# Spreading the left scores of an attention layer: one transposition and a trip through memory for twelve transpositions

**Trace summary.** The page is one execution under the profiler, slowest core; times in us unless marked ns, Lnnn a source line. Parts: engine busy times, 40 slices in busy tenths (PEclk is TensorE's granted clock), DMA queues, the critical chain, the costliest instruction groups (busy, mean ns, idle before and its releaser), DMA issues.

```text
span 378.8 us, 7637 instructions
## 1 busy us (share of the span) xinstructions
PE 373.1 (99%) x2896; PEld 358.3 (95%) x2896; DVE 313.0 (83%) x636; ACT 265.1 (70%) x418; POOL 84.1 (22%) x92
## 2 busy tenths in 40 slices
PE   8999999999999999999999999999999999999996
PEld 4999999999999999999988989999999999999996
DVE  6985799997999799979799779878999976766762
ACT  6776988886968597858356667656567766666771
POOL 4730010010001005000103701011211222345563
PEclk9999999999999999999999999999999999999999
DMA  7972045533443344000070056444345532211001
GB/s 251 290 199 69 2 126 166 155 111 112 112 112 111 111 111 112 0 0 2 0 232 34 2 153 208 140 147 126 105 138 153 151 92 80 78 51 57 14 16 42
DMA packets 21542, 39.47 MB, mean 104 GB/s; under 512 B 2044, under 2 KB 8968, under 8 KB 21512
## 3 DMA queue, kind: packets, MB, share of 16 engines
q1 hardware_dynamic: 12768, 22.03, 18.9%
q0 software_dynamic: 8448, 16.78, 15.3%
q10 hardware_dynamic: 296, 0.27, 0.2%
HBM read 36.97 MB, written 2.10 MB: 103 GB/s over the span
## 4 chain that ended last, share of the span: by engine, by line
PE 95%; DVE 1%; issue 1%; DMA 1%; ACT 1%; SPq 0%
PE ps L316 17%; PE ps L1469 8%; PE ps L1354 8%; PE ps L1340 8%; PE ps L1339 8%; PE ps L1471 8%; PE ps L1356 8%; PE ps L1355 8%; PE ps L1470 8%; PE ps L1453 4%; PE ps L1268 2%; PE ps L1279 2%; PE ps L1276 2%; PE ps L1230 1%; PE ps L1201 1%
## 5 line engine op out<-in xcount | busy, mean ns | idle before, releaser
L1469 PE MATMUL ps<-s_hi,pt_hi 128*128 128x258 f32 x256 | 75.1, 293 | 0.0
L1354 PE MATMUL ps<-ab_hi,e_hi 128*128 128x258 f32 x256 | 72.4, 283 | 0.0
L1471 PE MATMUL ps<-s_hi,pt_lo 128*128 128x258 f32 x256 | 72.2, 282 | 0.0
L1355 PE MATMUL ps<-ab_lo,e_hi 128*128 128x256 f32 x256 | 72.1, 282 | 0.0
L1356 PE MATMUL ps<-ab_hi,e_lo 128*128 128x258 f32 x256 | 72.1, 281 | 0.0
L1470 PE MATMUL ps<-s_lo,pt_hi 128*128 128x256 f32 x256 | 72.0, 281 | 0.0
L461 POOL TENSOR_TENSOR pt_lo<-kept,pt_hi 128x512 fp32r<-128x512 f32 (+3 forms) x36 | 43.8, 1243 | 113.4 <-ACT pt_hi L699 113.4
L1339 PE MATMUL ps<-ab_hi,adj_ring 128*128 128x258 f32 x256 | 62.0, 282 | 0.0
L1340 PE MATMUL ps<-ab_lo,adj_ring 128*128 128x258 f32 x256 | 61.8, 282 | 0.0
L1356 PEld LDWEIGHTS ps<-ab_hi,e_lo 128*128 128x128 f32 x256 | 48.6, 190 | 0.0
L1470 PEld LDWEIGHTS ps<-s_lo,pt_hi 128*128 128x128 f32 x256 | 48.6, 190 | 0.0
(11 more groups left out here) (158 smaller groups left out, 824.9 us busy)
## 6 DMA issues: line engine op xcount, KB each, us to landing
adj_ring<-in_adj_t_dram POOLq DMA_DIRECT2D x16, 1024.0 KB, 5.5
mask<-in_adj_dram SPq DMA_DIRECT2D x10, 512.0 KB, 4.1
mask_t<-in_adj_t_dram SPq DMA_DIRECT2D x8, 512.0 KB, 3.7
out_dram<-o_sb SPq DMA_DIRECT2D x16, 128.0 KB, 1.7
x_sb<-in_x_dram SPq DMA_DIRECT2D x2, 512.0 KB, 6.1
mask_t<-in_adj_t_dram SPq DMA_DIRECT2D x2, 448.0 KB, 5.8
mask<-in_adj_dram SPq DMA_DIRECT2D x2, 448.0 KB, 6.7
mask_t<-in_adj_t_dram SPq DMA_DIRECT2D x2, 384.0 KB, 3.4
```

The costliest lines, as they stand in the source:

```text
L1354: nc.tensor.matmul(ps[:, t, 0:DX], hi, ab_hi[:, j, 0, 0:DX], start=(j == 0), stop=False)
L1355: nc.tensor.matmul(ps[:, t, 0:D], hi, ab_lo[:, j, 0, 0:D], start=False, stop=False)
L1469: nc.tensor.matmul(o[:, 0:DX], pt_hi[:, j, :], s_hi[:, j, :], start=(j == 0), stop=False)
L1471: last = nc.tensor.matmul(o[:, 0:DX], pt_lo[:, j, :], s_hi[:, j, :], start=False, stop=(j == NT - 1))
```

**Starting point.**

| what | before |
|---|---|
| median of 3 runs | 381.97 us (381.57 to 382.46) |
| profiled execution, its own time | 380.5 us |
| its span | 378.8 us |
| TensorE busy | 373.1 us (99%) |
| VectorE busy | 313.0 us (83%) |
| ScalarE busy | 265.1 us (70%) |
| GpSimd busy | 84.1 us (22%) |
| granted TensorE clock, as share of full | 1.0 |

**Reference program.**

```python
h = z @ W_sa
s_left = h @ a_sa[0, :256]
s_right = h @ a_sa[0, 256:]
scores = s_left[:, None] + s_right[None, :]
e = where(adj != 0, exp(-leaky_relu(scores, 0.01)), 0)
x_a = (e / (sum(e, axis=1) + 1e-5)) @ h
x_b = adj @ (z @ W_gcnb) + b_gcnb
x = x + sigmoid(gate_a * x_a + gate_b * x_b)
```

**Change tried.** The left scores of tiles 4 to 15 (12 columns) are turned by one TensorE transposition into 12 rows of 128. ScalarE copies these to SBUF, SyncE stores them to a scratch tensor in device memory (6 KB), waits for the store, and loads the scratch row back repeated on all 128 partitions into `sl_bc`. Block 0 is spread as before. ScalarE waits for the load ahead of the score sum for block 1, pair 0.

```diff
@@ sync engine
+            sp.wait_ge(sl_rows_ready, 1)
+            sp.dma_start(sl_dram.rearrange("(t p) -> t p", p=P), sl_rows[:, :]).then_inc(sl_stored, 16)
+            sp.wait_ge(sl_stored, 16)
+            sp.dma_start(sl_bc[:, GN:N], sl_dram.partition_broadcast(P)).then_inc(sl_spread, 16)
             sp.wait_ge(e_used, ER + NG * PAIRS)
@@ scalar engine
-            def left_scores(g):
-                act.wait_ge(sl_done, g + 1)
-                nc.scalar.copy(sl_bc[:, g * GN:(g + 1) * GN], ps[:, g, :]).then_inc(sl_ready, 1)
+            def left_scores():
+                act.wait_ge(sl_done, 1)
+                nc.scalar.copy(sl_bc[:, 0:GN], ps[:, 0, :]).then_inc(sl_ready, 1)
...
                         score_exp(b, p + 1)
+                        if first and p + 2 == PAIRS:
+                            act.wait_ge(sl_spread, 16)
                         score_sum(b, p + 2)
...
             score_exp(0, 0)
-            for g in range(1, NG):
-                left_scores(g)
+            act.wait_ge(sl_turned, 1)
+            nc.scalar.copy(sl_rows[:, :], ps[0:NT - GT, 1, 0:P]).then_inc(sl_rows_ready, 1)
             act.wait_ge(sr_ready, 2)
-            act.wait_ge(sl_ready, NG)
@@ tensor engine
-            def spread_left(g):
-
-                pe.wait_ge(sleft_ready, 1 if g == 0 else 2)
+            def spread_left():
+
+                pe.wait_ge(sleft_ready, 1)
                 for t in range(GT):
-                    last = nc.tensor.transpose(ps[:, g, t * P:(t + 1) * P],
-                                               s_left[:, g * GT + t:g * GT + t + 1].broadcast_to([P, P]), ident[:, :])
+                    last = nc.tensor.transpose(ps[:, 0, t * P:(t + 1) * P],
+                                               s_left[:, t:t + 1].broadcast_to([P, P]), ident[:, :])
                 last.then_inc(sl_done, 1)
+
+            def turn_left():
+
+                pe.wait_ge(sleft_ready, 2)
+                nc.tensor.transpose(ps[0:NT - GT, 1, 0:P], s_left[:, GT:NT], ident[:, :]).then_inc(sl_turned, 1)
...
             gcn_quarter(0, 0)
-            for g in range(1, NG):
-                spread_left(g)
+            turn_left()
             for q in range(1, 4):
                 gcn_quarter(0, q)
             pe.wait_ge(ab_ready, 2)
-            pe.wait_ge(sl_ready, NG)
+            pe.wait_ge(sl_ready, 1)
+            pe.wait_ge(sl_rows_ready, 1)
```

More of the change, by code:

```diff
@@ L87, in build_two_graph_blocks @@
             mv_block = sb("mv_block", [P, GT, 2], f32, l0)
+            sl_rows = sb("sl_rows", [NT - GT, P], f32, l0)
             e_sum = sb("e_sum", [P, GT], f32, l0)
@@ L167, in build_two_graph_blocks @@
         sl_done, sl_ready = sem("sl_done"), sem("sl_ready")
+        sl_turned, sl_rows_ready = sem("sl_turned"), sem("sl_rows_ready")
+        sl_stored, sl_spread = sem("sl_stored"), sem("sl_spread")
         sr_ready, gx_ready, ab_ready = sem("sr_ready"), sem("gx_ready"), sem("ab_ready")
@@ L206, in build_two_graph_blocks @@
         out_stored = [sem("out_stored0"), sem("out_stored1")]
+        sl_dram = nc.dram_tensor("sl_dram", [(NT - GT) * P], f32).ap()
         xg = x.rearrange("(g t p) d -> g p t d", t=GT, p=P)
@@ L557, in _ @@
                     centre_span(r + 5)
-            left_scores(0)
+            left_scores()
             def score_sum(b, p):
@@ L1326, in _ @@
                     transpose_span(r + 4)
-            spread_left(0)
+            spread_left()
             def gcn_quarter(b, q):
```

**Effect.** About level: a run takes 0.4% less time than it did.

| what | before | after |
|---|---|---|
| median of 9 runs | 381.97 us (380.73 to 382.71) | 380.60 us (379.51 to 381.17) |
| ratio after / before | | 0.996 (0.9942 to 0.9977) |
| profiled execution, its own time | 380.5 us | 380.6 us |
| its span | 378.8 us | 378.9 us |
| TensorE busy | 373.1 us, 2896 matmuls | 372.3 us, 2885 matmuls |

The kernel became faster by 1.37 us at the medians. With the ratio's interval that is 0.9 to 2.2 us. The two profiled executions differ by 0.1 us the other way, so the span of one profile can't be used as the result here; the trace has to be read by stretches.

What follows compares the result with a forecast made beforehand. The prediction took TensorE to bound the kernel, with 95% of the chain of waits. Its 1.1 us gain, with ScalarE's saving and the transfer off the path, gave 381.97 - 1.1 = 380.9 us, range 380.2 to 381.9.

Steps and rivals of the forecast that it cites:

- TensorE's stream has no gap, so what it doesn't issue comes off the end: Around the edited place at 39.30 to 40.53 us, TensorE runs without a gap; removed issue time shortens the kernel, absent new waits.
- 1.1 us gained, eleven at about 0.10 us: TensorE drops twelve transpositions, 1.23 us from 39.30 to 40.53, and keeps one of about 0.1 us: 1.1 us gained.
- ScalarE saves three copies, off the path, which keeps it ahead of an earlier TensorE: From 40.11 us ScalarE swaps 1.54 us of copies for one of 0.2; scores run 1.3 us earlier, exponentials stay ahead.
- The store and the load are hidden: 6 KB store and 768 KB load, from about 40.5 us, land near 48, perhaps 52; first read about 64, slack at least 12.
- The other side, about 383.5 us by crowded adjacency loads or a late landing: Load crowds block 1's adjacency loads or lands after 64 us, stalling ScalarE, then TensorE some 3 us; slower by over 0.2%: 0.05.

**Why the prediction was right.**

The main cause is that TensorE bounds the kernel and no longer issues eleven transpositions. Across the edited place its stream took 1.34 us before and 0.15 us after, 1.19 us less. With eleven unread transpositions put back alone, the changed kernel took 381.7 us (ratio to before 0.9991) instead of 380.6 (0.996). With 44 of them it took 385.4 us: 4.8 us more at the end for 4.8 us more at 45 us into the run. The forecast was 380.9 us, a gain of 1.1; the medians gave 380.6, a gain of 1.37.

- **TensorE's stream has no gap, so what it doesn't issue comes off the end.** Right. The shift arrived one for one within what the times resolve, at 1.2 us and at 4.8 us.
- **1.1 us gained, eleven at about 0.10 us.** Right, slightly small: 1.19 us, 0.109 us each. The forecast took the twelve from their first start to the start of the matmul behind them, 1.23 us. But the second matmul behind them comes 0.20 us after the first in place of 0.12, so that they cost about 1.31 us. The one left was forecast at about 0.1 us, and costs 0.11: its two neighbours and the next matmul start at 40.06, 40.21 and 40.41 us, 0.35 us for two steps that normally take 0.24.
- **ScalarE saves three copies, off the path, which keeps it ahead of an earlier TensorE.** Right with the change as made, and the second half of that sentence matters. With the three copies put back alone, TensorE stood 0.36 us at the first neighbour sum of block 1, as VectorE had read block 0's sums out of those banks only at 59.94 us, and the stretch up to the second layer took 179.59 us instead of 179.11. In the kernel before, that read ended at 59.69 and TensorE came at 60.63. As TensorE starts 0.14 us behind the read's end when it has to wait for it, 0.80 us of slack were left, less than the 1.19 us gained. So ScalarE's relief isn't a gain by itself, but by the traces about 0.5 of the 1.2 us would have been lost without it; the times (380.62 us with the copies back) don't resolve that. With VectorE's read moved one pair ahead the loss vanished (179.12 us), with the copies in place.
- **The store and the load are hidden.** Right. The load lands near 48.3 us (forecast near 48) and is read at 65.11 (forecast about 64, and later by the 0.9 us by which this profile's stream started later); the slack was 16.8 us where at least 12 were forecast. That the landing came out so close is partly luck: the store kept the load back by 2.94 us from issue to issue, where 1.7 us were assumed, the load took 4.1 us, where 5.5 were assumed, and the errors cancel. With both left out, and the scores of the later blocks read from block 0's, the kernel took 380.26 us with the same ratio of 0.996. The Trainium skill, page "DMA: Bandwidth & Descriptors", section "Anatomy of one DMA — SWDGE (gpsimd) path", says of transfers issued by GpSimd that the fixed cost is mostly the wait for the write to be confirmed, longest for a target in device memory. The store here is issued by SyncE; no run here separates such a wait from the rest of its 2.94 us.
- **The other side, about 383.5 us by crowded adjacency loads or a late landing.** It did not happen. The first four adjacency loads behind the trip land in 5.4 to 5.6 us, as before the change, and there is no new wait at either place in the trace.

The two first profiles have equal spans (378.8 and 378.9 us), although the medians differ by 1.37 us. Of the gain of 1.19 us, 0.90 us went into a later start of the stream (35.95 against 35.05 us at the first spreading) and 0.44 us into the last stretch, where a load of the transposed mask near 225 us landed in 5.7 instead of 4.9 us. The same is seen without the change: a second profile of the kernel before has 35.64 us and 5.9 us, and a span of 380.0. What makes the start-up scatter was not looked into. Between the medians' 1.37 us and the trace's 1.19 us nothing needs a cause, as the ratio's interval is 0.9 to 2.2 us.

**What to carry to other kernels.**

Where TensorE's stream has no gaps, a small layout job on it is priced by the interval between starts of its instructions. Moving it to idle DMA queues gains that, less what stays on the engine, if the first reader is late enough. Before counting on the gain, look at the next places where the bound engine takes over a buffer from another one: compare the slack there with the shift, since an engine that looked off the path may have to come earlier by the difference. When a change is of the size of the scatter, compare profiles by stretches between common marks, not by spans.

**What the runs showed of the hardware.**

- A transposition is recorded with 272 ns, but takes 0.109 us of TensorE's time when others follow (44 in 4.79 us). The Trainium skill, page "TensorE: Matmul & The Clock Gate", section "Part 4: PE-mode transpose", has about 275 ns for one of 128x128 in bf16 in a kernel's context. The recorded duration here, 272 ns in f32, agrees, but it is the interval, not that duration, that came off the end.
- One transposition between two matmuls of 258 columns costs 0.11 us, of which the next start shows only 0.03: its successor starts 0.03 us after it, the one behind that 0.20 us later, and then again 0.12 us pass from start to start. After twelve transpositions the second matmul behind them also starts 0.20 us after the first. So the price has to be read over two starts behind the place, not one.
- A load of 768 KB that repeats a 6 KB row on 128 partitions landed in 4.1 us. In that time the DMA engines were busy for 63%, and for 5% in the same stretch of the kernel without the store and load.
- Executions scatter by enough to hide a gain of 0.3% in one profile: TensorE came to the first spreading at 35.05 to 36.84 us, and the same mask load landed in 4.9 to 5.9 us.
